# Edge softmax of a graph layer: the divide moved behind the turn to edge-per-partition layout

## The edit

The weights `w` (the exponentials) and the denominators `denom` are both turned to columns by TensorE, into two column ranges of the PSUM tile `pS`. VectorE takes the reciprocal of the turned denominators (128 partitions x batch size instead of batch size x 128), and the product of the turned weights with it writes `alpha_col`. The product in the row layout and the plain copy out of PSUM are gone. The step lists have one entry fewer, and the turn back stands before the reciprocal.

```diff
-CALM = (2, 3, 4, 5, 6, 7, 8, 9, 10, 11, 11, 12, 15, 16)
-BRISK = (1, 2, 2, 3, 3, 4, 5, 6, 6, 7, 7, 8, 11, 12)
+CALM = (2, 3, 4, 5, 6, 7, 8, 9, 10, 11, 14, 15, 16)
+BRISK = (1, 2, 2, 3, 3, 4, 5, 6, 6, 7, 10, 11, 12)
...
-(TURN, Z, LEAKY, RUNMAX, SEGMAX, SHIFT, EXPO, RUNSUM, SEGSUM, DENOM, RECIP, ALPHA, BACK, COLUMNS) = (
+(TURN, Z, LEAKY, RUNMAX, SEGMAX, SHIFT, EXPO, RUNSUM, SEGSUM, DENOM, BACK, RECIP, COLUMNS) = (
...
-        rdenom = sb("rdenom", [BMAX, P])
-        alpha = sb("alpha", [BMAX, P])
+        rdenom = sb("rdenom", [P, BMAX])
...
+        def turned_weights(k):
+            return pS[:, P:P + BATCHES[k]]
+
+        def turned_denoms(k):
+            return pS[:, 2 * P:2 * P + BATCHES[k]]
...
-            def turn_alphas(k):
-                pe.wait_ge(s_alpha, k + 1)
+            def turn_back(k):
                 n = BATCHES[k]
-                pe.transpose(pS[:, P:P + n], alpha[0:n, :], ident[0:n, 0:n]).then_inc(s_alphaT, 1)
+                pe.wait_ge(s_exp, k + 1)
+                pe.wait_ge(s_denom, k + 1)
+                pe.transpose(turned_weights(k), w[0:n, :], ident[0:n, 0:n])
+                pe.transpose(turned_denoms(k), denom[0:n, :], ident[0:n, 0:n]).then_inc(s_turned_back, 1)
...
                     if part == "denom":
                         dve.wait_ge(s_soft, done + 6)
                         dve.tensor_scalar(denom[rows, :], segsum[rows, :], 1e-16, None, ALU.add)\
-                            .then_inc(s_soft, 1)
+                            .then_inc(s_denom, 1)
                     if part == "recip":
-                        dve.wait_ge(s_soft, done + 7)
-                        dve.reciprocal(rdenom[rows, :], denom[rows, :]).then_inc(s_soft, 1)
-                    if part == "alpha":
-                        dve.wait_ge(s_soft, done + 8)
-                        dve.tensor_tensor(alpha[rows, :], w[rows, :], rdenom[rows, :], ALU.mult)\
-                            .then_inc(s_alpha, 1)
+                        dve.wait_ge(s_turned_back, k + 1)
+                        dve.reciprocal(rdenom[:, 0:BATCHES[k]], turned_denoms(k)).then_inc(s_recip, 1)
 
             def columns(k):
 
-                dve.wait_ge(s_alphaT, k + 1)
-                dve.tensor_copy(alpha_col[:, START[k]:START[k + 1]], pS[:, P:P + BATCHES[k]])\
-                    .then_inc(s_ready, 1)
+                dve.wait_ge(s_recip, k + 1)
+                dve.tensor_tensor(alpha_col[:, START[k]:START[k + 1]], turned_weights(k),
+                                  rdenom[:, 0:BATCHES[k]], ALU.mult).then_inc(s_ready, 1)
...
-                softmax(0, "runsum", "segsum", "denom", "recip", "alpha")
+                softmax(0, "runsum", "segsum", "denom")
                 scores([SCORED_BEFORE + 5])
+                softmax(0, "recip")
                 columns(0)
```

More of the change, by code:

```diff
@@ L125, in first_use @@
     return next(t for t in range(-1, NT) if need(t + 1) >= g)
-CALM = (2, 3, 4, 5, 6, 7, 8, 9, 10, 11, 11, 12, 15, 16)
-BRISK = (1, 2, 2, 3, 3, 4, 5, 6, 6, 7, 7, 8, 11, 12)
+CALM = (2, 3, 4, 5, 6, 7, 8, 9, 10, 11, 14, 15, 16)
+BRISK = (1, 2, 2, 3, 3, 4, 5, 6, 6, 7, 10, 11, 12)
 PACE = [None] + [BRISK] * 5 + [CALM] * (NB - 6)
 DONE = [-1] + [first_use(START[k]) - LEAD_M - PACE[k][-1] for k in range(1, NB)]
-(TURN, Z, LEAKY, RUNMAX, SEGMAX, SHIFT, EXPO, RUNSUM, SEGSUM, DENOM, RECIP, ALPHA, BACK, COLUMNS) = (
-    [None] + [DONE[k] + PACE[k][i] for k in range(1, NB)] for i in range(14))
+(TURN, Z, LEAKY, RUNMAX, SEGMAX, SHIFT, EXPO, RUNSUM, SEGSUM, DENOM, BACK, RECIP, COLUMNS) = (
+    [None] + [DONE[k] + PACE[k][i] for k in range(1, NB)] for i in range(13))
 PENALTY_AT = [None] + [max(0, Z[k] - 3) for k in range(1, NB)]
@@ L474, in gnn_kernel @@
         s_exp = sem("s_exp")
-        s_alpha = sem("s_alpha")
-        s_alphaT = sem("s_alphaT")
+        s_denom = sem("s_denom")
+        s_turned_back = sem("s_turned_back")
+        s_recip = sem("s_recip")
         s_ready = sem("s_ready")
@@ L1094, in _ @@
                 turn_scores(0)
-                turn_alphas(0)
+                turn_back(0)
                 for g in range(need(0) + 1):
@@ L1108, in _ @@
                     if t in BACK:
-                        turn_alphas(BACK.index(t))
+                        turn_back(BACK.index(t))
                     project(t)
@@ L1356, in softmax @@
             def softmax(k, *parts):
-                rows, done = slice(0, BATCHES[k]), 8 * k
+                rows, done = slice(0, BATCHES[k]), 6 * k
                 for part in parts:
@@ L1537, in _ @@
                                            (SEGMAX, "segmax"), (SHIFT, "shifted"), (RUNSUM, "runsum"),
-                                           (SEGSUM, "segsum"), (DENOM, "denom"), (RECIP, "recip"),
-                                           (ALPHA, "alpha")):
+                                           (SEGSUM, "segsum"), (DENOM, "denom"), (RECIP, "recip")):
                         if t in steps_of:
```

## The computation

```python
h = x @ Wn.T + bn
e = edge_attr @ We.T + be
xj = h[src]
a = leaky_relu(sum((xj + e) * attn, -1), 0.01)
m = segment_max(a, dst)                 # per target node
a = exp(a - m[dst])
denom = segment_sum(a, dst)
a = a / (denom[dst] + 1e-16)
out = relu(segment_sum(xj * a[:, None], dst))
return layernorm(x + out)
```

## The kernel as it stood

| | |
|---|---|
| time, median of 3 runs | 650.86 us (649.75 to 651.03) |
| profiled execution: own time / span | 650.36 us / 648.6 us |
| TensorE matmul busy | 591.5 us (91%) |
| VectorE busy | 587.1 us (91%) |
| ScalarE busy | 499.9 us (77%) |
| GpSimd busy | 439.2 us (68%) |
| granted TensorE clock, mean | 0.991 |
| chain that ended last | PE 56%, DVE 30%, issue 5%, POOL 3%, DMA 3%, ACT 1% |

### One profiled run, no edit

The page is one execution under the profiler, slowest core; times in us unless marked ns, Lnnn a source line. Parts: engine busy times, 40 slices in busy tenths (PEclk is TensorE's granted clock), DMA queues, the critical chain, the costliest instruction groups (busy, mean ns, idle before and its releaser), DMA issues.

```text
span 648.6 us, 12909 instructions
## 1 busy us (share of the span) xinstructions
PE 591.5 (91%) x3402; PEld 532.2 (82%) x3402; DVE 587.1 (91%) x2491; ACT 499.9 (77%) x1143; POOL 439.2 (68%) x403
## 2 busy tenths in 40 slices
PE   3789289999999999999999999999999999999990
PEld 2677177889989888899899989999999999999990
DVE  3799499999999999999999999999999999889872
ACT  5532045679989788899899989989998998998762
POOL 4577577878887888778788778867877741125332
PEclk9999999999999999999999999999999999999996
DMA  7886665158778778788788878787777776669633
GB/s 241 294 279 195 145 187 171 53 173 260 238 229 255 231 234 255 214 240 255 234 245 242 257 214 254 236 251 249 243 230 247 238 233 191 188 190 323 208 129 122
DMA packets 127969, 143.89 MB, mean 222 GB/s; under 512 B 14028, under 2 KB 116437, under 8 KB 127895
## 3 DMA queue, kind: packets, MB, share of 16 engines
q1 hardware_dynamic: 111430, 116.24, 57.1%
q0 software_dynamic: 15632, 26.45, 14.5%
q10 hardware_dynamic: 832, 0.35, 0.2%
HBM read 106.73 MB, written 51.63 MB: 244 GB/s over the span
## 4 chain that ended last, share of the span: by engine, by line
PE 56%; DVE 30%; issue 5%; POOL 3%; DMA 3%; ACT 1%; POOLq 0%; DVEq 0%; ACTq 0%
PE R L1082 35%; PE A L1072 17%; DVE junk L1177 6%; DVE X L1456 6%; DVE stats L1462 5%; DVE M L1420 4%; DVE X L1164 2%; PE pC L1037 2%; DVE ea_own L1164 1%; POOL G L754 1%; POOL rstd L779 1%; DMA rows_i<-in_dst,row_i 1%; DMA G<-in_x,srcidx 1%; DMA c_lin<-c_out 1%; PE R L988 1%
## 5 line engine op out<-in xcount | busy, mean ns | idle before, releaser
L1082 PE MATMUL R<-WT,AT 128*128 128x256 f32 x1564 | 401.8, 384 | 6.1 <-ACT AT L906 4.6
L754 POOL DMA_INDIRECT G<-in_x,srcidx x313 | 328.6, 1050 | 98.0 <-issue 80.2
L1082 PEld LDWEIGHTS R<-WT,AT 128*128 128x128 f32 x1564 | 275.4, 190 | 35.4 <-ACT AT L906 8.2
L1072 PE MATMUL A<-M,G 128*128 128x160 f32 x1252 | 222.2, 300 | 0.7 <-DVE M L1420 0.7
L1072 PEld LDWEIGHTS A<-M,G 128*128 128x128 f32 x1252 | 204.8, 191 | 16.9 <-DVE M L1420 0.8
L915 ACT ACTIVATE R<-bn_all,has_col 128x256 f32<-128x256 f32 x391 | 186.9, 479 | 35.8 <-DVE X L1456 34.1
L921 ACT ACTIVATE X<-X,nmr,rstd 128x256 f32<-128x256 f32 x358 | 210.1, 588 | 4.9 <-DVE nmr L1497 4.9
L1456 DVE SCALAR_TENSOR_TENSOR X<-R,X 128x256 f32<-128x256 f32 x391 | 159.9, 409 | 17.2 <-PE R L1082 16.1
L906 ACT COPY AT<-A 128x320 f32<-128x320 f32 x313 | 131.2, 419 | 44.3 <-PE A L1072 32.9
L1462 DVE BATCH_NORM_STATS2 stats<-X 128x6 f32<-128x256 f32 x391 | 160.3, 410 | 0.0
L779 POOL TENSOR_TENSOR rstd<-var_e,power 128x16 f32<-128x16 f32 (+3 forms) x29 | 75.8, 2615 | 79.3 <-DVE var_e L1491 79.0
(11 more groups left out here) (146 smaller groups left out, 270.1 us busy)
## 6 DMA issues: line engine op xcount, KB each, us to landing
X<-in_x SPq DMA_DIRECT2D x97, 512.0 KB, 5.5
out<-X SPq DMA_DIRECT2D x97, 512.0 KB, 3.7
X<-in_edge_attr SPq DMA_DIRECT2D x21, 320.0 KB, 4.8
ea_own<-in_edge_attr SPq DMA_DIRECT2D x18, 320.0 KB, 4.4
G<-in_x,srcidx POOLq DMA_INDIRECT x313, 4.0
X<-in_L_gnn_Wn SPq DMA_DIRECT2D x1, 256.0 KB
X<-in_x SPq DMA_DIRECT2D x1, 256.0 KB, 3.7
out<-X SPq DMA_DIRECT2D x1, 256.0 KB, 3.9
```

Source lines behind the costliest of these rows:

```text
L754: pool.indirect_dma_start(G[:, g % RG, :], None, x, bass.IndirectOffsetOnAxis(ap=srcidx[:, g:g + 1], axis=0), bounds_check=N - 1, oob_is_e ...
L1072: mm = pe.matmul(A[g % 2][:, c * SPAN:(c + 1) * SPAN], G[:, g % RG, c * P:(c + 1) * P], M[:, g % MR, :], start=True, stop=True)
L1082: mm = pe.matmul(projected(t), AT[:, c, at:at + P], WT[:, c, :], start=False, stop=(c == KC - 1), skip_group_check=True)
```

## On the chip

New time over old: 0.9977, so close to no change.

The changed kernel takes 649.07 us (median of 20 runs, 647.89 to 650.32) against 650.61 us (median of 20 runs, 649.23 to 652.41) for the kernel before on the same chip. The ratio is 0.9977, 95% interval 0.9968 to 0.9985: faster by 1.5 us, where 4.1 us had been forecast. The profiled execution took 649.2 us, with a span of 647.4 us.

What follows compares the result with a forecast made beforehand. VectorE was taken to bound the kernel to about 300 us, then TensorE. Gains of 0.9, 2, 1.9 and perhaps 0.5 us, less 0.5, were summed as some 4.5, less a little for moved waits: 646.5 us, range 643.8 to 649.3.

Steps and rivals of the forecast that it cites:

- The reciprocal's time: VectorE, each batch: goes with the free size, from 941 ns for 128 elements to about 0.28 us for 32 columns, 0.17 for 16.
- 950 to 1,050 had been reckoned: VectorE, each of 12 batches: 0.95 to 1.05 us less, from the cheaper reciprocal and the dropped row product.
- The strongest way to the other side: Reciprocal waits for TensorE mid-step, keeping its price; 0.5 us lost per batch, about 653 us; chance of slower 0.10.
- A second transpose: TensorE, one small transpose more per batch: 0.13 us, below the present one's 244 ns, because it overlaps.
- In front of the loop: Batch 0, for whose weights TensorE waited 13.3 us: about 0.9 us comes off directly.
- up to about 300 us VectorE sets the pace: Up to about 300 us VectorE limits, with TensorE 2 to 5% below its own pace; from then on TensorE.
- batches 1 to 3: Before 200 us: 3 us of VectorE time freed, of which TensorE's small slack lets about 2 through.
- batches 4 and 5: Between 200 and 300 us: their freed VectorE time gives 1.9 us.
- the 0.5 us reckoned for them: Batches 8 to 11, where TensorE is full: VectorE's saving worth nothing, the added transposes cost about 0.5 us.

## Looking back

### Why the prediction was wrong

The prediction had 646.5 us (643.8 to 649.3), a gain of 4.1 us from the time of 650.6; the kernel took 649.07 us, a gain of 1.5. The direction was right. The time lies inside the range only because the range is wide (5.5 us against a gain of 1.5); the mechanism was not the one forecast.

**What was right.** The reciprocal's time does go with the free size, though less steeply than forecast (280 ns for 32 columns and 170 for 16, measured 341 and 249). With the product in the row layout gone too, VectorE was relieved of 920 ns per batch where 950 to 1,050 had been reckoned, and of 10.6 us of busy time in all. The strongest way to the other side, a reciprocal that stalls on TensorE in the middle of a step, did not come: 0.2 us in the whole kernel. A second transpose was put at 0.13 us because it would overlap; in the changed kernel it starts 0.08 to 0.10 us behind the first and ends 0.06 to 0.11 us after it. In front of the loop, the path from batch 0's first softmax step (78.8 us before, 79.3 after) to its weights (83.8 and 83.4) went from 5.0 to 4.1 us, as forecast; but the traces do not show that this reached the end, since the first output tile was added at 88.4 and 88.3 us.

**The step that failed.** The prediction read "up to about 300 us VectorE sets the pace", and let about 2 us through for batches 1 to 3 and 1.9 for batches 4 and 5, capped by TensorE's slack alone. It looked at two engines. GpSimd, with 79% of the stretch from 200 to 300 us, was left out, and so was taken to have slack. It was full as well: between 84 and 400 us it was busy 253.6 of 316 us, and all but 1.3 us of the rest were gaps of at most 0.3 us, one before each gather. In place of the 3.9 us the changed kernel had no lasting lead some 290 us into the run: its output tile 140 was added at 290.8 us, against 290.3 before. (The terms that the prediction lists also add up to 4.8 us, 0.9 + 2 + 1.9 + 0.5 - 0.5, and not to its 4.5; this is not what made it fail.) The Trainium skill, page "Perfetto Trace Analysis", section "DMA Instruction — SWDGE (GPSIMD)", says that the profile's end of such a DMA is the end of GpSimd's writing of descriptors and not of the data's movement. The trace agrees: in the kernel before, a gather's rows land 4.0 us after its issue (median), and GpSimd is busy with it for 1.05 us of them.

**The main cause, shown.** The time freed on VectorE turned into waits for GpSimd's one queue of gathers and powers. Between 84 and 400 us VectorE's busy time fell by 6.3 us, and its waits for GpSimd's power and for gathered rows rose by 6.4 us (5.4 to 11.8), while GpSimd issued the same 205 gathers and computed the same 13 powers. With the old reciprocal put back beside the new for the first five batches these waits fell back to 4.8 us, and the kernel took 650.22 us. When GpSimd's power was made a cheap product in both kernels, the change was worth 3.83 us (646.58 to 642.75), close to the 4.1 that had been forecast, and the lead at output tile 140 was 4.7 us (one execution each), about what the prediction had let through by then (0.9 + 2 + 1.9); when the cheap product came first but the power was still done behind it, so that the queue was no shorter than before, the change was worth 1.75 us (650.79 to 649.04; 1.0 by the ratios to the kernel before). The rival, that TensorE's added transposes took the gain, fell: with one of the two left out the kernel took 649.41 us, 0.9973 of the kernel before, where the changed kernel has 0.9977; the intervals of about 0.001 (0.65 us) either way have no room for the missing 2.6 us. Whether the transposes cost the 0.5 us reckoned for them, these intervals cannot tell. That the power had slowed VectorE's own instructions is ruled out by the traces: VectorE's adds took 406 to 408 ns with the power and with the cheap product alike.

**What stays open.** Which batches give the 1.5 us that came through. By one execution of each kernel the changed one draws ahead between the output tiles 140 and 200 (290 to 377 us, 0.5 us behind and 1.4 us ahead), though its lead goes up and down by 1 to 2 us on the way; with the old reciprocal put back beside the new for batches 0 to 4 alone (the last of them at 221 us) it took 650.22 us, 1.0 us more by the ratios, which would place that much earlier. The intervals overlap, and the two were not told apart.

### What to carry to other kernels

Before a saving on a full engine is counted, ask of every other engine in that stretch not how busy it is but what its gaps are made of: an engine whose idle time is all gaps of one small size before its own DMA issues can be full at a busy share of 80%, as GpSimd was here. A saving is worth no more than the distance to the next full engine, and two engines can be full at once with few waits between them to show it (5.4 us in 316 here). To see whether a hidden limit ate a gain, relieve the suspect in the kernel before and in the changed one alike, and compare the two distances.

### What the runs showed of the hardware

GpSimd's power of 128 x 16 values took 3.03 us on average between 84 and 400 us, and a product of the same shape 0.39 us there, in the changed kernel with the product. Each indirect gather of 128 rows took 1.05 us of GpSimd, with a gap of about 0.3 us before it in these kernels, so I estimate that a queue of nothing but such gathers shows as some 78% busy (1.05 of 1.35).

VectorE's reciprocal took 941 ns for 128 values per partition, whether on 16 or on 32 partitions, 341 ns for 32 values per partition on 128 partitions, read from PSUM, and 249 ns for 16: about 6 ns for each further value. A product took 286 ns for 128 values per partition and 164 ns for 32 (the latter read from PSUM), some 1.3 ns for each further value. The Trainium skill, page "VectorE: DVE Perf Modes", section "First, the fixed hardware budget", says that the reciprocal is an iterated divide with a repeat count of 8; the trace agrees in so far as a further value cost about five times what it cost in a product (6 against 1.3 ns); no run here shows the count of 8.
